# The output projection of the set-up as three fp32r products on split operands

## Chip, cores and metric
The kernel runs on the 8 cores of one Trainium2 chip, one launch, each core on its own 1024 rows of the result. The metric is the device time of the slowest core in microseconds (us).

## The reference
One layer of a graph network over 8192 nodes with 256 features. Each core needs, for its own rows, both an attention over all nodes and a state branch:

```
Wh = x @ W                                   # 8192 x 256
e  = Wh @ a_src + (Wh @ a_dst).T             # 8192 x 8192
e  = where(e > 0, e, 0.2 * e);  masked by adj
h_attn = softmax(e) @ Wh
B, C, dt = split(Wh @ W_bcdt + b_bcdt)
Asm = softmax(dt + A);  ab = Asm * B @ abp_w + abp_b
h_part, z = split((Wh * ab) @ W_hz + b_hz)           # 512 columns each
hs = (h_part * silu(z) + h_part * D) @ out_w + out_b  # 512 -> 256: the output projection
hs = hs * (1 + C @ cp_w + cp_b)
# then: gate from [h_attn, hs], feature branch, fused sum, two layer norms, residual
```

## The kernel before
The program has three parts that run one after another on every engine: `before` (the set-up), `attend` (the main loop over 64 tiles of 128 nodes) and `after` (gate, feature branch, norms). Each engine has its own list of steps, written out by hand in the order in which they run; semaphores join the lists.

In the set-up the 1024 own rows are two groups of 512 columns. A group g goes through: `project` (Wh), `dt`, `b`, softmax of dt, `abp`, `h0` (the product Wh * ab), the hidden layer `hz(g, m)` for four blocks m, each with a half z and a half h, and `out_part(g)`, the output projection, over k = 0 to 3. For a block m ScalarE makes `z_silu` and `add_D` in the tile `sz`, and VectorE makes `u_product`, that is (h + bias) * (silu(z) + D), over it. `state_block` turns the two banks of the projection into `hs`.

Most products are done with operands that are split into a high part, a copy rounded to fp32r by ScalarE, and a low part, the value less the high part, by VectorE or GpSimd; `product` (lines 122 to 131) then makes three fp32r matmuls: high by high, low weight by high, high weight by low. `out_part` (lines 378 to 385) is different before the change: one matmul in plain fp32 for each k and each of two blocks of 128 outputs, from `out_w` as loaded and from `sz`. The matmul of line 384 shows as two records in the trace.

Beside this VectorE computes `scores(h)`: 16 halves of four dot products each, one for each tile of 128 nodes (line 528). From all of them come the extremes: VectorE's reductions (lines 576 to 579), a transpose on TensorE (`turn_extremes`, line 391), a reduction (line 582), a spreading matmul (line 397), the copy of line 588 and the factors (lines 590 to 597). With these ScalarE computes three exponentials (lines 471 to 474), for which it loads a table. Then the main loop begins.

The hand-written orders around the output projection are, on TensorE (end of the list), and on VectorE (end of the list, `stt` being the multiply-add instruction):

```python
hz(1, 0), hz(1, 1), out_part(0), hz(1, 2), turn_extremes(), hz(1, 3, (0,)), spread_extremes(), hz(1, 3, (1,)), out_part(1)
...
state_0, state_1 = keep["last_steps"]
weight(0), g_low(0), state_0(), state_1(), weight(1)
```

In the main loop, for a tile t, VectorE makes `weight(t)` (line 873), ScalarE its high part `w_high(t)` (line 798), VectorE its low part `w_low(t)` (line 879), and TensorE 24 matmuls (lines 771, 772, 775). ScalarE and VectorE split the scaled features too: `g_scale`, `g_high`, `g_low`. The adjacency comes in 32 chunks of two tiles in four slots; chunk 4 is loaded when the weights of tiles 0 and 1 are made.

The eight banks of PSUM go round: a step on TensorE waits until the reader of its bank's last use is done. The projection's two banks were last those of `hz(0, 2)`; those of `hz(0, 3)` go to `hz(1, 2)`.

## Time and profile before
| | |
|---|---|
| time, median of 3 runs | 355.45 us (355.23 to 356.55) |
| the profiled execution: time | 358.48 us |
| its spans, by core | 349.5 to 356.6 us; slowest core 0 |
| busy on core 0 | TensorE 92%, VectorE 84%, ScalarE 66%, GpSimd 21% |
| mean granted TensorE clock, by core | 0.967 to 0.981 |
| output projections (line 384) on core 0 | 15.6 us in 32 records of 16 matmuls |
| DMA on core 0 | 68.5 MB, 192 GB/s over the span |

A time in the profile counts from the first instruction of its core. PE is TensorE, PEld its weight loads, DVE VectorE, ACT ScalarE, POOL GpSimd, SP SyncE; a small q behind a name is an engine's sequencer. In brackets behind an instruction stand the idle time of its engine ahead of it and what ended it. Instructions of an engine overlap a little at their ends, so a start-to-start distance is shorter than a duration. The granted clock is 1.00 at 2.4 GHz and 0.50 at 1.2 GHz.

### The profile page before, as it was taken

Reading aid. Unit: us, or ns where it says so; the run is one execution under the profiler, and the core shown is the slowest. Engines: PE = TensorE matmul, PEld = TensorE weight load, DVE = VectorE, ACT = ScalarE, POOL = GpSimd, SP = SyncE. Lnnn points to the kernel's source line nnn. Section 1 sums busy time; section 2 is a strip of 40 time slices with the busy share of each in tenths; the row PEclk is TensorE's granted clock in tenths of the full one; section 3 lists DMA queues with packets and bytes.
Section 4 is the critical chain, followed back from the end, with each engine's and each line's share of the span. In section 5 each row is a group of like instructions: output and inputs, shape, how many; then the busy total and the mean of one; then the engine's idle time right before and its main releaser. Section 6 shows DMA issues by size and latency. Waiting matters only on the chain.

```text
span 356.6 us, 6540 instructions; the slowest of 8 cores (349.5 to 356.6 us)
## 1 busy us (share of the span) xinstructions
PE 328.8 (92%) x2387; PEld 304.2 (85%) x2387; DVE 300.6 (84%) x530; ACT 235.4 (66%) x411; POOL 73.8 (21%) x66
## 2 busy tenths in 40 slices
PE   1989999998999599999999999999999999999960
PEld 0755785658999598999999999999999999999960
DVE  1478899559996596989999999999995877897985
ACT  3665461456662665769996869696856788895721
POOL 0100000002543121333314132331016101111121
PEclk9999888999999899999999999999999999999996
DMA  7994379805799999999999998997000000000001
GB/s 185 349 331 154 119 250 282 295 0 189 241 205 193 348 303 333 308 348 334 316 323 331 341 297 311 295 287 280 0 6 4 0 2 0 3 2 30 2 29 59
DMA packets 24051, 68.50 MB, mean 192 GB/s; under 512 B 2000, under 2 KB 15056, under 8 KB 18896
## 3 DMA queue, kind: packets, MB, share of 16 engines
q1 hardware_dynamic: 24016, 68.06, 60.2%
q8 instruction: 19, 0.31, 0.4%
q14 instruction: 16, 0.13, 0.1%
HBM read 67.00 MB, written 1.05 MB: 191 GB/s over the span
## 4 chain that ended last, share of the span: by engine, by line
PE 81%; DMA 7%; DVE 5%; SPq 3%; issue 2%; ACT 1%; POOLq 0%; POOL 0%; DVEq 0%; ACTq 0%
PE ps L775 14%; PE ps L771 13%; PE ps L772 13%; PE ps L128 10%; PE ps L129 9%; PE ps L130 9%; DMA ring_xt_slot<-xt_slices 5%; PE ps L384 4%; PE ps L330 2%; DMA early_xt_raw<-xt_own 2%; SPq L682 2%; DVE ring_m L873 2%; DVE ring_w_lo L879 1%; PE ps L1115 1%; PE ps L365 1%
## 5 line engine op out<-in xcount | busy, mean ns | idle before, releaser
L771 PE MATMUL ps<-ring_g_hi,ring_w_hi 128*128 128x258 f32 x504 | 125.5, 285 | 5.0 <-ACT ring_w_hi L798 5.0
L772 PE MATMUL ps<-ring_g_lo,ring_w_hi 128*128 128x258 f32 x504 | 124.8, 284 | 0.0
L771 PEld LDWEIGHTS ps<-ring_g_hi,ring_w_hi 128*128 128x128 f32 x504 | 96.3, 191 | 5.6 <-issue 5.6
L772 PEld LDWEIGHTS ps<-ring_g_lo,ring_w_hi 128*128 128x128 f32 x504 | 96.6, 192 | 0.2 <-issue 0.2
L737 POOL COPY ring_x_in<-f_all 128x2 f32<-128x2 f32 x32 | 52.6, 1650 | 169.3 <-DVE ring_g_lo L885 116.9
L873 DVE SCALAR_TENSOR_TENSOR ring_m<-he,q_all,ring_adj 128x1024 f32<-128x1024 f32 x64 | 81.8, 1278 | 5.4 <-DMA ring_adj<-adj_chunks 3.4
L879 DVE SCALAR_TENSOR_TENSOR ring_w_lo<-ring_m,ring_w_hi 128x1024 fp32r<-128x1024 f32 x64 | 77.9, 1218 | 8.5 <-ACT ring_w_hi L798 8.3
L798 ACT ACTIVATE ring_w_hi<-ring_m 128x1024 fp32r<-128x1024 f32 x64 | 67.4, 1054 | 16.7 <-DVE ring_m L873 16.4
L775 PE MATMUL ps<-ring_g_hi,ring_w_lo 128*128 128x258 f32 x504 | 70.9, 283 | 1.8 <-DVE ring_w_lo L879 1.8
L775 PEld LDWEIGHTS ps<-ring_g_hi,ring_w_lo 128*128 128x128 f32 x504 | 65.0, 189 | 2.0 <-DVE ring_w_lo L879 2.0
L783 ACT ACTIVATE ring_x_in<-ring_x_in,f_all 128x256 f32<-128x256 f32 x64 | 28.8, 497 | 14.1 <-DMA ring_x_in<-x_chunks 14.1
L792 ACT CAST ring_g_hi<-ring_x_in 128x516 fp32r<-128x516 f32 x32 | 19.8, 618 | 17.8 <-PE ps L775 17.7
L528 DVE SCALAR_TENSOR_TENSOR early_junk<-early_x_sb,early_wd 128x256 f32<-128x256 f32 x64 | 22.9, 418 | 0.0
L885 DVE TENSOR_TENSOR ring_g_lo<-ring_x_in,ring_g_hi 128x516 fp32r<-128x516 f32 x32 | 22.0, 688 | 0.0
L832 ACT ACTIVATE ring_xt_slot<-ring_xt_slot 128x1024 f32<-128x1024 f32 x16 | 16.9, 1053 | 4.3 <-DMA ring_xt_slot<-xt_slices 4.3
L1185 ACT ACTIVATE gate_v_raw<-gate_v_raw,columns_sb 128x256 f32<-128x256 f32 x32 | 17.5, 595 | 2.8 <-DVE gate_v_raw L1272 2.6
L1175 ACT ACTIVATE gate_v_raw<-ps,late_first_bias 128x256 f32<-128x256 f32 x32 | 13.4, 472 | 6.2 <-PE ps L130 6.2
L384 PE MATMUL ps<-long_sz,long_out_w 128*128 128x512 f32 x32 | 15.6, 645 | 0.0
L456 ACT ACTIVATE long_sz<-ps,columns_sb 128x512 f32<-128x512 f32 x8 | 5.5, 686 | 14.7 <-PE ps L130 14.7
L128 PE MATMUL ps<-long_h_hi,long_W_hz_hi 128*128 128x512 f32 x32 | 14.7, 459 | 0.0
L1277 DVE TENSOR_TENSOR gate_v_lo<-gate_v_raw,gate_v_high_lo 128x512 fp32r<-128x512 f32 x16 | 11.0, 687 | 4.0 <-ACT gate_v_high_lo L1187 4.0
L1057 POOL TENSOR_TENSOR gate_st<-gate_st,minus_half 128x2 f32<-128x2 f32 x8 | 5.9, 740 | 36.5 <-DVE gate_st L1266 36.5
(208 smaller groups left out, 611.3 us busy)
## 6 DMA issues: line engine op xcount, KB each, us to landing
ring_adj<-adj_chunks SPq DMA_DIRECT2D x32, 1024.0 KB, 10.9
early_x_sb<-x_chunks SPq DMA_DIRECT2D x8, 1024.0 KB, 9.0
ring_x_in<-x_chunks SPq DMA_DIRECT2D x32, 256.0 KB, 12.2
ring_xt_slot<-xt_slices SPq DMA_DIRECT2D x16, 512.0 KB, 13.3
early_xt_raw<-xt_own SPq DMA_DIRECT2D x4, 256.0 KB, 6.9
long_W_hz_raw<-W_hz SPq DMA_DIRECT2D x1, 1024.0 KB, 10.2
late_g_w_raw<-g_w SPq DMA_DIRECT2D x1, 1024.0 KB, 10.8
late_fe_w_raw<-fe_w SPq DMA_DIRECT2D x2, 512.0 KB, 18.2
```

The lines of the kernel that those rows point to most:

```text
L128: nc.tensor.matmul(out, w_hi[:, k, cols], a_hi(k), start=(k == 0), stop=False)
L129: nc.tensor.matmul(out, w_lo[:, k, cols], a_hi(k), start=False, stop=False)
L130: last = nc.tensor.matmul(out, w_hi[:, k, cols], a_lo(k), start=False, stop=(k == K - 1))
L384: last = nc.tensor.matmul(out[b], raw["out_w"][:, k, b * P:(b + 1) * P], sz[:, g, k], start=(k == 0), stop=(k == DK - 1))
L737: nc.gpsimd.tensor_copy(x_in[:, c % XS, :, F], f_all[:, c * CHUNK:(c + 1) * CHUNK]).then_inc(sem["f_column"], 1)
L771: nc.tensor.matmul(ps[:, s, 0:FE], w, g_hi[:, t % GR], start=begin, stop=False)
L772: nc.tensor.matmul(ps[:, s, 0:FE], w, g_lo[:, t % GR], start=False, stop=False)
L775: last = nc.tensor.matmul(ps[:, s, 0:FE], w_lo[:, t % WS, s * P:(s + 1) * P], g_hi[:, t % GR], start=False, stop=False)
L783: nc.scalar.activation(x_in[:, c % XS, k, 0:F], x_in[:, c % XS, k, 0:F], ACT.Copy, scale=f_all[:, t:t + 1]).then_inc(sem["g"], 1)
L798: nc.scalar.activation(w_hi[:, t % WS], m[:, t % MS], ACT.Relu).then_inc(sem["w_hi"], 1)
L873: stt(out=m[:, t % MS], in0=r_bc, scalar=q_all[:, t:t + 1], in1=a, op0=ALU.max, op1=ALU.min).then_inc(sem["m"], 1)
L879: stt(out=w_lo[:, t % WS], in0=m[:, t % MS], scalar=0.0, in1=w_hi[:, t % WS].bitcast(F32), op0=ALU.max, op1=ALU.subtract).then_inc(sem["w_ ...
```

## The change
`out_w` is split into a high part (ScalarE, one copy, behind `b_copy(0)`) and a low part (VectorE, one subtraction, `low_out`, behind `maximum(1)`). The product u is split as well, block by block: ScalarE copies it to `u_hi` (`u_high(g, m)`), VectorE subtracts (`u_low(g, m)`), in new places of their lists. `out_part` makes three fp32r matmuls where it made one in fp32, and waits for both parts of each block. `sz`, `u_hi` and `u_lo` hold one group only, so some steps of group 1 wait for group 0. The last `u_low(1, 3)` stands behind `weight(0)` in the list of the main loop. Two semaphores (`x_column`, `ahead`) are folded into others, with the counts that belong to it. The core of the diff:

```diff
@@ -63,8 +63,8 @@
-HIGH_AT = {"W": 1, "W_bcdt": 2, "W_hz": 3}
-LOW_AT = {"W": ("low_v", 1), "W_bcdt": ("low_p", 1), "W_hz": ("low_v", 3)}
+HIGH_AT = {"W": 1, "W_bcdt": 2, "W_hz": 3, "out_w": 5}
+LOW_AT = {"W": ("low_v", 1), "W_bcdt": ("low_p", 1), "W_hz": ("low_v", 3), "out_w": ("low_v", 4)}
@@ -207,9 +207,6 @@
-            if n == "out_w":
-                raw[n] = arena.place(n, [P, k, c])[:, :, :]
-                continue
@@ -224,9 +221,10 @@
+    u_hi, u_lo = long("u_hi", [P, DK, COLS], F32R), long("u_lo", [P, DK, COLS], F32R)
...
-    sz = long("sz", [P, GROUPS, DK, COLS])
+    sz = long("sz", [P, DK, COLS])
@@ -376,12 +374,19 @@
         def out_part(g):
-            pe.wait_ge(sem["in_out_w"], 16)
+            weight(pe, "out_w")
+
+            def parts(k):
+                pe.wait_ge(sem["u_hi"], g * DK + k + 1)
+                pe.wait_ge(sem["u_lo"], g * DK + k + 1)
...
-                pe.wait_ge(sem["u"], g * DK + k + 1)
+                parts(k)
...
-                    last = nc.tensor.matmul(out[b], raw["out_w"][:, k, b * P:(b + 1) * P], sz[:, g, k], start=(k == 0), stop=(k == DK - 1))
+                    cols = slice(b * P, (b + 1) * P)
+                    nc.tensor.matmul(out[b], hi["out_w"][:, k, cols], u_hi[:, k], start=(k == 0), stop=False)
+                    nc.tensor.matmul(out[b], lo["out_w"][:, k, cols], u_hi[:, k], start=False, stop=False)
+                    last = nc.tensor.matmul(out[b], hi["out_w"][:, k, cols], u_lo[:, k], start=False, stop=(k == DK - 1))
@@ -453,25 +458,35 @@
         def z_silu(g, m):
...
-            nc.scalar.activation(sz[:, g, m], made(f"hz{m}", g, 0), ACT.Silu, bias=column("b_hz", DK + m)).then_inc(sem["sz"], 1)
+            if g:
+                act.wait_ge(sem["u_lo"], (g - 1) * DK + m + 1)
+            nc.scalar.activation(sz[:, m], made(f"hz{m}", g, 0), ACT.Silu, bias=column("b_hz", DK + m)).then_inc(sem["sz"], 1)
         def add_D(g, m):
...
-            nc.scalar.activation(sz[:, g, m], sz[:, g, m], ACT.Identity, bias=column("D")).then_inc(sem["sd"], 1)
+            nc.scalar.activation(sz[:, m], sz[:, m], ACT.Identity, bias=column("D")).then_inc(sem["sd"], 1)
+
+        def u_high(g, m):
+            act.wait_ge(sem["u"], g * DK + m + 1)
+            if g:
+                act.wait_ge(sem["out_mm"], (g - 1) * DK + m + 1)
+            nc.scalar.copy(u_hi[:, m], sz[:, m]).then_inc(sem["u_hi"], 1)
...
-        high_part("W_hz", 0), dt_copy(0), wh_parts(1), high_part("W_hz", 1), softmax(0), dt_copy(1), b_copy(0), s_copy(0), softmax(1)
+        high_part("W_hz", 0), dt_copy(0), wh_parts(1), high_part("W_hz", 1), softmax(0), dt_copy(1), b_copy(0), high("out_w"), s_copy(0), softmax(1)
...
-        z_silu(0, 0), add_D(0, 0), z_silu(0, 1), add_D(0, 1), z_silu(0, 2), add_D(0, 2), z_silu(0, 3), add_D(0, 3)
-        z_silu(1, 0), add_D(1, 0), z_silu(1, 1), add_D(1, 1), z_silu(1, 2), add_D(1, 2), z_silu(1, 3), add_D(1, 3)
+        z_silu(0, 0), add_D(0, 0), z_silu(0, 1), add_D(0, 1), u_high(0, 0), z_silu(0, 2), add_D(0, 2), u_high(0, 1), z_silu(0, 3), add_D(0, 3), u_high(0, 2)
+        z_silu(1, 0), add_D(1, 0), u_high(0, 3), z_silu(1, 1), add_D(1, 1), u_high(1, 0), z_silu(1, 2), add_D(1, 2), u_high(1, 1), z_silu(1, 3), add_D(1, 3)
+        u_high(1, 2)
...
+        u_high(1, 3)
@@ -483,6 +498,10 @@
         def low_hz(k):
...
+
+        def low_out():
+            dve.wait_ge(sem["weight_hi"], HIGH_AT["out_w"])
+            nc.vector.tensor_tensor(lo["out_w"][:, :, :], raw["out_w"], hi["out_w"][:, :, :].bitcast(F32), ALU.subtract).then_inc(sem["low_v"], 1)
@@ -558,7 +577,20 @@
         def u_product(g, m):
...
-            stt(out=sz[:, g, m], in0=made(f"hz{m}", g, 1), scalar=column("b_hz", m), in1=sz[:, g, m], op0=ALU.add, op1=ALU.mult).then_inc(sem["u"], 1)
+            stt(out=sz[:, m], in0=made(f"hz{m}", g, 1), scalar=column("b_hz", m), in1=sz[:, m], op0=ALU.add, op1=ALU.mult).then_inc(sem["u"], 1)
+
+        def u_low(g, m):
+            if g:
+                dve.wait_ge(sem["out_mm"], (g - 1) * DK + m + 1)
+            low(u_lo[:, m], sz[:, m], u_hi[:, m], "u_hi", g * DK + m + 1, "u_lo")
@@ -567,10 +599,10 @@
-        low_W(), xt_low(0), wh_low(0), dt_bias(), xt_low(1), low_hz(0), maximum(0), wh_low(1), low_hz(1), c_weights(), shares(0), scores(0), ab(0), maximum(1), scores(1)
+        low_W(), xt_low(0), wh_low(0), dt_bias(), xt_low(1), low_hz(0), maximum(0), wh_low(1), low_hz(1), c_weights(), shares(0), scores(0), ab(0), maximum(1), low_out(), scores(1)
...
-        u_product(0, 0), scores(8), u_product(0, 1), scores(9), scores(10), u_product(0, 2), scores(11)
-        scores(12), u_product(0, 3), scores(13), scores(14), u_product(1, 0), scores(15)
+        u_product(0, 0), scores(8), u_low(0, 0), u_product(0, 1), scores(9), u_low(0, 1), scores(10), u_product(0, 2), scores(11), u_low(0, 2)
+        scores(12), u_product(0, 3), scores(13), u_low(0, 3), scores(14), u_product(1, 0), scores(15), u_low(1, 0)
@@ -582,7 +614,7 @@
-        u_product(1, 2)
+        u_low(1, 1), u_product(1, 2)
@@ -598,8 +630,8 @@
-        u_product(1, 3)
-        keep["last_steps"] = lambda: state_block(1, 0), lambda: state_block(1, 1)
+        u_product(1, 3), u_low(1, 2)
+        keep["last_steps"] = lambda: u_low(1, 3), lambda: state_block(1, 0), lambda: state_block(1, 1)
@@ -740,7 +772,7 @@
     def x_row(pe):
-        pe.wait_ge(sem["x_column"], FK)
+        pe.wait_ge(sem["x_slice"], SLICES + FK)
@@ -954,8 +986,8 @@
-            state_0, state_1 = keep["last_steps"]
-            weight(0), g_low(0), state_0(), state_1(), weight(1)
+            last_u, state_0, state_1 = keep["last_steps"]
+            weight(0), last_u(), g_low(0), state_0(), state_1(), weight(1)
@@ -1300,7 +1332,7 @@
-                dve.wait_ge(sem["ahead"], 1)
+                dve.wait_ge(sem["gated"], QUARTERS + 1)
```

## Rows read from the trace of the kernel before
**Rows 1.** Spans and mean granted clock of the cores.
```profile
core 0: 356.6 us, clock 0.973
core 1: 350.4 us, clock 0.969
```
**Rows 2.** TensorE's timeline, core 0: start us, us, what, idle before and releaser.
```profile
35.64 0.75 PE L128 MATMUL ps<-long_h_hi,long_W_hz_hi 128*128 128x512 f32 x1
...
67.25 0.27 PE L391 MATMUL ps<-ident,loc 128*2 128x128 f32 x1
...
68.84 0.38 PE L397 MATMUL ps<-early_both,tiny 2*128 2x2 f32 x2
...
81.49 1.23 PE L775 MATMUL ps<-ring_g_hi,ring_w_lo 128*128 128x258 f32 x8 [1.82 <-DVE ring_w_lo L879]
```
**Rows 3.** The chain of work that ended last, core 0: start us, us, what.
```profile
55.71 0.26 PE ps L129
...
56.23 8.40 PE ps L384 x16
...
65.81 0.23 PE ps L130
...
70.80 6.88 PE ps L384 x16
```
**Rows 4.** Stages of core 0: busy us (x instructions) by engine, clock, DMA share, GB/s.
```profile
60.00:64.00 4.00, 4.00 (x10) 1.62 (x8) 2.96 (x13) 0.00 (x0) 0.00 (x0) 0.81 0.92 295
...
70.70:74.00 3.30, 3.30 (x9) 1.45 (x8) 1.33 (x3) 3.29 (x6) 0.55 (x4) 1.00 0.01 5
...
82.00:90.00 8.00, 8.00 (x69) 8.00 (x69) 8.00 (x9) 5.29 (x8) 2.61 (x2) 1.00 0.70 242
```
**Rows 5.** VectorE's timeline from 62 us, core 0.
```profile
62.19 0.15 DVE L579 TENSOR_SCALAR loc<-loc 128x1 f32<-128x1 f32 x1
...
64.67 1.41 DVE L566 SCALAR_TENSOR_TENSOR hs<-ps,columns_sb,long_c 128x512 f32<-128x512 f32 x2 [1.65 <-PE ps L384]
...
69.25 0.16 DVE L588 COPY ext<-ps 128x2 f32<-128x2 f32 x1 [0.51 <-PE ps L397]
...
73.60 1.28 DVE L873 SCALAR_TENSOR_TENSOR ring_m<-he,q_all,ring_adj 128x1024 f32<-128x1024 f32 x1 [1.95 <-ACT he L474]
...
77.70 1.41 DVE L566 SCALAR_TENSOR_TENSOR hs<-ps,columns_sb,long_c 128x512 f32<-128x512 f32 x2 [2.13 <-PE ps L384]
```
**Rows 6.** ScalarE's timeline, core 0.
```profile
20.67 1.06 ACT L410 CAST long_W_hz_hi<-long_W_hz_raw 128x1024 fp32r<-128x1024 f32 x1
...
26.62 0.59 ACT L425 COPY s_bc<-ps 128x512 f32<-128x512 f32 x1 [1.03 <-PE ps L330]
...
41.05 0.62 ACT L452 CAST long_h_hi<-long_wh 128x512 fp32r<-128x512 f32 x1 [4.16 <-DVE long_wh L552]
...
70.47 1.28 ACT L471 ACT_TABLE_LOAD   x1
...
72.35 1.04 ACT L474 ACTIVATE he<-he 128x1024 f32<-128x1024 f32 x1
```
**Rows 7.** DMA issues, core 0: KB each, us to landing.
```profile
long_out_w<-out_w SPq DMA_DIRECT2D x1, 512.0 KB, 9.6
```
**Rows 8.** VectorE's timeline up to 62 us, core 0.
```profile
21.99 1.21 DVE L485 TENSOR_TENSOR long_W_hz_lo<-long_W_hz_raw,long_W_hz_hi 128x1024 fp32r<-128x1024 f32 x1
...
30.35 0.18 DVE L537 RECIPROCAL early_st<-early_st 128x4 f32<-128x4 f32 x1 [0.20 <-ACT early_e L444]
...
34.80 1.35 DVE L509 TENSOR_TENSOR long_h_lo<-long_wh,long_h_hi 128x512 fp32r<-128x512 f32 x2
...
43.36 1.29 DVE L509 TENSOR_TENSOR long_h_lo<-long_wh,long_h_hi 128x512 fp32r<-128x512 f32 x2
...
58.27 0.42 DVE L528 SCALAR_TENSOR_TENSOR early_junk<-early_x_sb,early_wd 128x256 f32<-128x256 f32 x1
```
**Rows 9.** The stage table, core 1.
```profile
82.00:90.00 8.00, 8.00 (x57) 8.00 (x56) 8.00 (x9) 5.25 (x8) 3.44 (x2) 0.79 0.75 279
```

More of the change, by code:

```diff
@@ L560, in u_product, with u_part @@
             dve.wait_ge(sem["h_mm"], g * DK + m + 1)
-            stt(out=sz[:, g, m], in0=made(f"hz{m}", g, 1), scalar=column("b_hz", m), in1=sz[:, g, m], op0=ALU.add, op1=ALU.mult).then_inc(sem["u"], 1)
+            stt(out=sz[:, m], in0=made(f"hz{m}", g, 1), scalar=column("b_hz", m), in1=sz[:, m], op0=ALU.add, op1=ALU.mult).then_inc(sem["u"], 1)
[3 more added lines that the diff above has]
+            low(u_lo[:, m], sz[:, m], u_hi[:, m], "u_hi", g * DK + m + 1, "u_lo")
+        def u_part(g, *halves):
+            for m in range(DK):
+                u_product(g, m)
+                if m:
+                    u_low(g, m - 1)
+                scores(halves[m])
+            u_low(g, DK - 1)
         def state_block(g, b):
@@ L836, in x_slice @@
                     a, b = k * SLICES // FK, (k + 1) * SLICES // FK
-                    nc.scalar.activation(xpart[:, a:b], xpart[:, a:b], ACT.Copy, accum_out=xpart[:, SLICES + k:SLICES + k + 1]).then_inc(sem["x_column"], 1)
+                    nc.scalar.activation(xpart[:, a:b], xpart[:, a:b], ACT.Copy, accum_out=xpart[:, SLICES + k:SLICES + k + 1]).then_inc(sem["x_slice"], 1)
         first_free(act)
@@ L1294, in ahead @@
             dve.wait_ge(sem["gated"], q + 1)
-            stt(out=he[:, :, cols(q)], in0=tg[:, q], scalar=0.5, in1=hs[:, :, cols(q)], op0=ALU.mult, op1=ALU.add).then_inc(sem["ahead"], 1)
+            stt(out=he[:, :, cols(q)], in0=tg[:, q], scalar=0.5, in1=hs[:, :, cols(q)], op0=ALU.mult, op1=ALU.add).then_inc(sem["gated"], 1)
         def fuse_sum(q):
```

## The prediction
> **What bounds the kernel now.** I read the spans of the cores first, then TensorE's timeline and the chain of work for the set-up, the stage table with clock and DMA, and VectorE's and ScalarE's timelines beside them. The profiled execution took 358.48 us and its slowest core 356.6 us [rows 1]; the median of the runs shown is 355.45 us. I work out a difference on core 0 of the profiled execution and take it off the median, since 2 us of launch and 1 us between executions are the same before and after.
>
> TensorE has almost no gap from 35.64 us, the first product of the hidden layer, to 77.7 us [rows 2, 3]. In the chain of work the two output projections occupy 8.40 us from 56.23 and 6.88 us from 70.80 [rows 3]; each is 8 fp32 products of 512 columns (16 records, two for one product), so 1.05 and 0.86 us a product. The difference is the clock: granted 0.81 in 60 to 64 us, 1.00 after 70.7, where it is 2.4 GHz [rows 4]. The second projection ends at 77.7 us, VectorE then makes the two state blocks (1.41 us) [rows 5], a tile of weights and its low part, and TensorE sat idle for 1.82 us until that low part at 81.49 us [rows 2]. Everything after hangs on that instant: the queues carry 5 GB/s from 70.7 us [rows 4], because the next adjacency load waits for the weight that stands behind the state blocks. So data and compute of the main loop shift together with the end of the second projection, and the change is worth what it moves that end.
>
> **Part 1, TensorE's products.** Each fp32 product becomes three fp32r products. The same kind, `product` in the hidden layer, advances by 0.26 us a matmul at clock 0.81 and by 0.23 us at 1.00 [rows 3]. First projection: 24 x 0.26 = 6.2 for 8.40, saves 2.2 us. Second: 24 x 0.23 = 5.5 for 6.88, saves 1.4 us. If the operands were there in time this would be 3.6 us.
>
> **Part 2, the split of `out_w`.** On ScalarE the high part is a copy of 1024 columns, 1.06 us. It is put ahead of `s_copy(0)`, where ScalarE idled 1.03 us before 26.62 us [rows 6]: nothing. Its data landed 9.6 us after their issue at about 7 us [rows 7] and are now wanted near 25.6: nothing. On VectorE the low part costs 1.13 us (one of the same size took 1.21, of which 0.08 overlaps the next) and is queued ahead of `scores(1)`, `shares(1)`, `scores(2)`, `ab(1)`, `h0(0)` and `h0_low(0)`. VectorE had idled 0.20 us ahead of `shares(1)` at 30.35 [rows 8] and as much ahead of `ab(1)`, so 0.73 us remain at `h0_low(0)`. TensorE's first hidden product at 35.64 started 0.15 us after the first of the pair `h0_low(0)` at 34.80 [rows 8] was done (34.80 + 0.68), so it starts some 0.65 us late. VectorE's longer idle ahead of `h0(1)` is no cover: that wait is for TensorE, which is now late itself. From there both engines run 0.65 us late.
>
> **Part 3, the split of u, group 0.** A low part is a subtraction over 512 columns: a pair took 1.29 us, of which 0.09 overlaps what follows, so 0.60 us each [rows 8]. The high part is a ScalarE copy of 512 columns, 0.62 us [rows 6]; it runs beside the four scores after each `u_product` (1.4 us), so `u_low` finds it done. `u_low(0, 3)` follows `scores(13)`, which ended at 58.27 [rows 8]: 58.27 + 0.65 + three earlier `u_low` at 0.60 = 60.7, ready at 61.4. TensorE starts the projection at 56.23 + 0.65 = 56.9 and has done the first three k at 56.9 + 18 x 0.26 = 61.6. No stall; it ends at 63.1 for 64.6, so TensorE is now 1.5 us early. ScalarE's `z_silu(0, 2)` and later ones queue behind the waits of `u_high`; between two `u_product` lie 2 us, room for a copy, a Silu and an addition. `z_silu(1, 0)` slips to about 56, and its bank is wanted again only in the last projections. I price this at nothing; what covers it are the scores, and without them it is rival (c).
>
> **Part 4, the extremes.** VectorE's last step of the extremes, at 62.19 us [rows 5], now has the low part of the weight and five `u_low` ahead: 62.19 + 0.65 + 5 x 0.60 = 65.84, ready at 66.0. Before, TensorE took the extremes up only at 67.25 [rows 2]; now it is there at 65.8 and takes them at 66.1, so the 3.65 us vanish in the slack. VectorE goes on with `u_product(1, 1)` and, no longer waiting for them (it idled 1.65 us at 64.67 [rows 5]), the state blocks of group 0: 65.9 + 0.67 + 1.33 = 67.9. Two small steps of together half a us follow, so the spreading matmul starts at about 68.55 for 68.84 [rows 2]. Then the inserted `u_low(1, 1)` and the `u_product(1, 2)` behind it end at 69.62: the copy of the extremes slips from 69.25 to 69.62 [rows 5], and the factors that ScalarE needs from about 70.05 to 70.4.
>
> **Part 5, the end.** ScalarE copies `u_high(1, 2)` from 69.75 to 70.35 and then loads the exponential's table: 70.4, as before at 70.47 [rows 6]. So the exponentials end where they did, 72.35 + 1.04 = 73.4, and VectorE starts `weight(0)` at 73.60 [rows 5]. Behind it `u_low(1, 3)` starts at 74.8 and is ready at 75.5; its high part is a copy after the last exponential, done by 74.0. TensorE took 1.96 us from the spreading matmul to the second projection [rows 2, 3]; now 68.55 + 1.96 + 18 x 0.23 = 74.65 for three k, and it waits 0.9 us. The fourth k takes 6 x 0.23 = 1.4 us and 0.2 until it can be read: 77.1 for 77.7. The `g_high(0)` that the inserted copy delays by 0.6 us is done before `g_low(0)` is reached at 75.4, and `g_low(0)` before the projection ends. So of 3.6 us on TensorE about 0.55 reach the main loop: 0.65 is paid back for the weight, and 2.4 turn into waits for VectorE and ScalarE. Forecast 355.45 - 0.55 = 354.9 us. The renamed semaphores cost nothing: same waits, same places.
>
> Bounds of the costs no row shows: low parts of 0.60 us or, by the pair of 1.35 [rows 8], 0.68, seven of them on the path: up to 0.55 more, which eats the gain. I take 0.60, as they have work queued behind them. Downward, if `u_high(1, 2)` delayed no table load, 0.5 more gain. The likeliest case alone: 354.0 to 356.0.
>
> **The rivals.** (a) TensorE sets the end after all: 0.65 - 2.2 - 1.4 = -2.9, so 352.5. For it: the chain of work is TensorE through the whole set-up. Against it: the last low part stands behind `weight(0)`, which waits for the exponentials [rows 5, 6]. 12%.
>
> (b) The clock. After the idle 1.82 us core 1 issued 57 matmuls in 82 to 90 us at mean clock 0.79, core 0 69 at 1.00 [rows 4, 9]; 12 x 8 / 69 = 1.4 us lost. The new wait of 0.9 us makes such a fall likelier. Against it: cores that later wait for adjacency absorb it. Or the 0.81, which covers the dense fp32r stretch and ends with or after the fp32 projection, is held on: in the second projection it costs 0.2 us, because the fourth k waits anyway, but 5 us of it in the main loop cost 5 x (1/0.81 - 1) = 1.2 us. Either comes to about +0.9: 356.3. 14%. On this second way the Trainium skill speaks against the change: TensorE: Matmul & The Clock Gate, section Seeing it yourself, says that a peak-current limiter takes a die to 13/16 of the clock when three of its cores run dense matmuls and holds it while the load lasts. By that rule nothing eases the load at the projections any more and 356.3 is what comes; the rows agree with its level, 0.81, but the main loop at 1.00 with TensorE busy throughout [rows 4] speaks against its being held there, which gives 354.9.
>
> (c) Slower: the hand-offs are exposed. `u_product`, `u_high`, `u_low` go from VectorE to ScalarE and back eight times between 48 and 76 us. If each costs a hand-off of 0.2 us (from the exponential's end at 73.39 to 73.60 [rows 5, 6]) and 0.15 us of longer work, it is 8 x 0.35 = 2.8 us: +2.25, 357.7. It decides once the chain is 2.4 us later than I have it. Against it: 1.4 us of scores stand between. 15%.
>
> (d) Memory. Core 0 ended 6.2 us after core 1 [rows 1] on the same work. If cores that now arrive at other times meet so once more for half of that, it is +2.5: 358. 7%.
>
> The forecast has 52%. A measurement of this kernel tells about 0.5%, 1.8 us, from no change. Faster by more: (a) and some of the forecast's edge, 0.18. Slower by more: (c) and (d), 0.22. The rest 0.60. The range 352.6 to 357.4 reaches nearly to (a) and (c) and leaves out (d).
>
> **What would show it.** In the changed kernel: 24 matmuls in 6.2 us in the first projection and no gap before its last six; the hidden layer's first product 0.65 us late; the extremes' transpose near 66.1; the table load near 70.4; a gap of 0.9 us ahead of the last six matmuls of the second projection, released by VectorE's low part; the state blocks near 77.1, and 1.8 us of idle TensorE after. Wrong would be: a gap of several us in the hidden layer of group 1, a table load after 72, a clock under 1.00 past 80 us on the slowest cores, or no gap ahead of the last k.

## The result: 0.43% slower, and the profile after

The changed kernel took 357.94 us (median), the kernel before beside it on the same chip 356.55 us. The ratio is 1.0043 with a 95% interval of [1.0022, 1.0064], some 1.5 us slower where 0.55 us faster was forecast. The time also lies above the range, which ended at 357.4. Ratios here and below leave out the executions in which a die fell to a lower clock and the time rose by over 1.5%; without them the medians here are 357.83 and 356.29 us. The 3.04 us between forecast and median are the gain that did not come (0.55), the difference of the two medians (1.39) and 1.10 by which the median of all 15 runs of the kernel before lies above that of the three shown ahead, which are the first three of them.

The profiled execution of the changed kernel, spans and granted clock, for [rows 1]:

```profile
core 0: 350.3 us, clock 0.987
core 1: 356.1 us, clock 0.980
...
core 7: 355.8 us, clock 0.982
```

The profiled execution of before that the prediction stands on had 0.967 to 0.981. Here it is 0.979 to 0.987. Where the difference lies shows in the stage table of core 0, for the kernel before and then for the changed one. The columns are as in [rows 4]: length, then the busy time of TensorE, its weight loads, VectorE, ScalarE and GpSimd, then clock, DMA share and GB/s.

```profile
50.00:54.00 4.00, 4.00 (x17) 3.32 (x16) 4.00 (x21) 1.42 (x2) 0.00 (x0) 0.81 0.96 312
54.00:58.00 4.00, 4.00 (x13) 2.60 (x12) 4.00 (x22) 1.41 (x2) 0.00 (x0) 0.81 0.97 273
```

```profile
50.00:54.00 4.00, 4.00 (x20) 3.29 (x18) 4.00 (x19) 1.91 (x4) 0.00 (x0) 1.00 0.75 225
54.00:58.00 4.00, 4.00 (x19) 3.32 (x18) 4.00 (x19) 1.91 (x4) 0.00 (x0) 1.00 0.98 296
58.00:62.00 4.00, 2.42 (x12) 1.68 (x11) 4.00 (x19) 1.90 (x4) 0.00 (x0) 1.00 0.97 265
```

The clock is 1.00 where the kernel before had 0.81, here and still at 60 to 64 us [rows 4]. VectorE is busy in all 12 of the changed kernel's 12 us, while TensorE has a gap from 58 us on. TensorE's timeline on core 0, for [rows 2, 3]:

```profile
58.06 0.39 PE L389 MATMUL ps<-long_u_lo,long_out_w_hi 128*128 128x512 f32 x1
60.04 0.47 PE L387 MATMUL ps<-long_u_hi,long_out_w_hi 128*128 128x512 f32 x1 [1.58 <-DVE long_u_lo L528]
...
64.42 0.27 PE L396 MATMUL ps<-ident,loc 128*2 128x128 f32 x1
...
66.85 0.38 PE L402 MATMUL ps<-early_both,tiny 2*128 2x2 f32 x2 [0.47 <-DVE early_both L616]
...
73.90 0.47 PE L387 MATMUL ps<-long_u_hi,long_out_w_hi 128*128 128x512 f32 x1 [1.00 <-DVE long_u_lo L528]
...
79.36 1.23 PE L807 MATMUL ps<-ring_g_hi,ring_w_lo 128*128 128x258 f32 x8 [1.82 <-DVE ring_w_lo L911]
```

TensorE waits 1.58 us for a low part in the first projection, 0.47 us for the extremes, 1.00 us for a low part in the second, each time for VectorE. The 1.82 us before the main loop's first low part are as before. VectorE and then ScalarE on core 0, for [rows 5, 6]:

```profile
63.21 0.70 DVE L528 TENSOR_TENSOR long_u_lo<-long_sz,long_u_hi 128x512 fp32r<-128x512 f32 x1
64.21 0.15 DVE L611 TENSOR_SCALAR loc<-loc 128x1 f32<-128x1 f32 x1
64.96 1.40 DVE L598 SCALAR_TENSOR_TENSOR hs<-ps,columns_sb,long_c 128x512 f32<-128x512 f32 x2
...
67.98 0.14 DVE L620 COPY ext<-ps 128x2 f32<-128x2 f32 x1
...
73.07 0.68 DVE L528 TENSOR_TENSOR long_u_lo<-long_sz,long_u_hi 128x512 fp32r<-128x512 f32 x1
75.57 1.41 DVE L598 SCALAR_TENSOR_TENSOR hs<-ps,columns_sb,long_c 128x512 f32<-128x512 f32 x2 [1.21 <-PE ps L389]
```

```profile
68.73 1.28 ACT L485 ACT_TABLE_LOAD   x1
70.61 1.05 ACT L488 ACTIVATE he<-he 128x1024 f32<-128x1024 f32 x1
```

The transpose (64.42) starts 0.06 us after the `loc` that feeds it is done (64.21 + 0.15). In [rows 2, 5] it came 4.9 us after (62.19 + 0.15 to 67.25). TensorE now takes the extremes up as soon as they are there: they set when its next steps run. The experiments are about how much slack there was before, and why. By slack I mean the time that a result lies ready before the engine that needs it gets to it.

**The measure used below.** Loads end at other times on each core, so I count the set-up from VectorE's first `ab` product (27.49 us on core 0 before, 26.91 after) to the main loop's first matmul on a low part (81.49, 79.36), and take the mean over the eight cores. I call that the interval. It was 53.57 us in the profile of before that the prediction used, and 52.43 us in the changed kernel: shorter by 1.14, in a kernel that is 1.5 us slower. The two profiles are of different clocks.

### The profile page after: what moved, and what is told of

Its sections match the earlier page's. It is cut to its first block, busy times and chain, and to the rows that moved or that the text cites. A ratio compares the mean times of both kernels' runs of the same rounds, so it can differ in the third digit from the quotient of the medians.

```text
span 356.1 us, 6608 instructions; the slowest of 8 cores (350.3 to 356.1 us)
## 1 busy us (share of the span) xinstructions
PE 324.7 (91%) x2403; PEld 304.7 (86%) x2403; DVE 306.1 (86%) x539; ACT 240.8 (68%) x420; POOL 71.7 (20%) x66
## 3 DMA queue, kind: packets, MB, share of 16 engines
HBM read 67.00 MB, written 1.05 MB: 191 GB/s over the span
## 4 chain that ended last, share of the span: by engine, by line
PE 58%; DMA 10%; DVE 5%; issue 3%; SPq 2%; ACT 1%; POOLq 0%; POOL 0%; DVEq 0%; ACTq 0%
PE ps L807 12%; PE ps L803 12%; PE ps L804 12%; DMA ring_xt_slot<-xt_slices 10%; PE ps L128 6%; PE ps L130 6%; PE ps L129 6%; DVE ring_m L905 1%; DVE ring_w_lo L911 1%; PE ps L1147 1%; SPq L724 1%; PE ps L1140 1%; DVE gate_bn L1344 1%; ACT ring_w_hi L830 1%; PE ps L1108 1%
## 5 line engine op out<-in xcount | busy, mean ns | idle before, releaser
L769 POOL COPY ring_x_in<-f_all 128x2 f32<-128x2 f32 x32 | 50.5, 1584 | 173.3 <-DVE ring_g_lo L917 119.2
L807 PE MATMUL ps<-ring_g_hi,ring_w_lo 128*128 128x258 f32 x504 | 71.7, 285 | 1.8 <-DVE ring_w_lo L911 1.8
L807 PEld LDWEIGHTS ps<-ring_g_hi,ring_w_lo 128*128 128x128 f32 x504 | 65.8, 191 | 2.0 <-DVE ring_w_lo L911 2.0
L128 PE MATMUL ps<-long_h_hi,long_W_hz_hi 128*128 128x512 f32 x32 | 13.3, 415 | 0.1
L1095 POOL TENSOR_TENSOR gate_sd<-gate_sd,minus_half 128x2 f32<-128x2 f32 x8 | 6.6, 830 | 31.3 <-DVE gate_sd L1349 31.3
L130 PE MATMUL ps<-long_h_lo,long_W_hz_hi 128*128 128x512 f32 x32 | 12.5, 391 | 0.0
```

What stands on the lines that cost most here:

```text
L128: nc.tensor.matmul(out, w_hi[:, k, cols], a_hi(k), start=(k == 0), stop=False)
L130: last = nc.tensor.matmul(out, w_hi[:, k, cols], a_lo(k), start=False, stop=(k == K - 1))
L769: nc.gpsimd.tensor_copy(x_in[:, c % XS, :, F], f_all[:, c * CHUNK:(c + 1) * CHUNK]).then_inc(sem["f_column"], 1)
L807: last = nc.tensor.matmul(ps[:, s, 0:FE], w_lo[:, t % WS, s * P:(s + 1) * P], g_hi[:, t % GR], start=False, stop=False)
```

## The experiments

Each kernel ran beside the kernel before on one chip, in five rounds; ratios are to that. The kernels came in four groups of one chip each: the first four below, the next four, the next three, the last two. The recorded expectations say "set-up" for the interval.

**1. The semaphores alone** (the other hunks of the diff left out).

```diff
-        pe.wait_ge(sem["x_column"], FK)
+        pe.wait_ge(sem["x_slice"], SLICES + FK)
...
-                dve.wait_ge(sem["ahead"], 1)
+                dve.wait_ge(sem["gated"], QUARTERS + 1)
```

> The kernel before with only the two semaphores folded into others. All theories: no difference, ratio 1.000 within 0.002, and the state blocks of group 1 at the same time after the first instruction (75.8 to 80.2 us over the cores). If it comes out near 1.004, the folded semaphores are the cause and everything else falls.

Measured: 353.99 us, ratio 0.9993 [0.9966, 1.0020]. The semaphores do nothing that the ratio shows, so I take this kernel as the kernel before in a second profile. Its interval is 50.78 us on every core (standard deviation 0.01), 2.8 us less than in the first profile. Core 0: the stage table, then TensorE's timeline, then VectorE's last step of the extremes.

```profile
50.00:54.00 4.00, 4.00 (x16) 2.82 (x15) 4.00 (x20) 1.55 (x3) 0.00 (x0) 1.00 0.81 221
54.00:58.00 4.00, 4.00 (x10) 1.71 (x9) 4.00 (x19) 0.00 (x0) 0.00 (x0) 1.00 0.96 299
```

```profile
52.51 7.03 PE L384 MATMUL ps<-long_sz,long_out_w 128*128 128x512 f32 x16
...
62.11 0.27 PE L391 MATMUL ps<-ident,loc 128*2 128x128 f32 x1
...
65.50 7.03 PE L384 MATMUL ps<-long_sz,long_out_w 128*128 128x512 f32 x16
...
76.36 1.28 PE L775 MATMUL ps<-ring_g_hi,ring_w_lo 128*128 128x258 f32 x8 [1.82 <-DVE ring_w_lo L879]
```

```profile
59.63 0.15 DVE L579 TENSOR_SCALAR loc<-loc 128x1 f32<-128x1 f32 x1
```

At clock 1.00 the first projection advances as fast as the second, and the transpose starts at 62.11, 2.33 us after `loc` is done at 59.78. In [rows 2, 5] it was 4.9 us. The change puts 3.2 us of VectorE's work ahead of `loc` (interval's start to `loc`: 34.06 us here, 37.29 changed), more than this slack.

**2. TensorE's part alone.** Three fp32r matmuls for one in fp32, on operands that are there anyway (those of the hidden layer); nothing is split, and the state branch's result is not the layer's.

```diff
-                    last = nc.tensor.matmul(out[b], raw["out_w"][:, k, b * P:(b + 1) * P], sz[:, g, k], start=(k == 0), stop=(k == DK - 1))
+                    nc.tensor.matmul(out[b], hi["W_hz"][:, k % FK, cols], h0_hi[g][:, k % FK], start=(k == 0), stop=False)
+                    nc.tensor.matmul(out[b], lo["W_hz"][:, k % FK, cols], h0_hi[g][:, k % FK], start=False, stop=False)
+                    last = nc.tensor.matmul(out[b], hi["W_hz"][:, k % FK, cols], h0_lo[g][:, k % FK], start=False, stop=(k == DK - 1))
```

> The kernel before (semaphores folded) with both output projections as 24 fp32r matmuls each, but on operands that are there already (the hidden layer's weights and input, so the state branch is not the right one); no split of u or of out_w. It takes the TensorE part of the change alone. My set-up arithmetic: first projection 8.40 to 6.2, second 6.88 to 5.5, main loop starts 3 to 3.6 us earlier. Theory Set-up (what the set-up gains the kernel gains): ratio 0.990 to 0.992. Theory Loop (the first third of the main loop takes back what the set-up gives, because its loads are late there): ratio 0.996 to 1.002, with more TensorE idle between 20 and 80 us after the loop's first low part.

Measured: 350.98 us, 0.9889 [0.9854, 0.9924]; interval 47.92, that is 2.86 less than in experiment 1.

```profile
62.31 0.27 PE L394 MATMUL ps<-ident,loc 128*2 128x128 f32 x1
...
75.16 1.23 PE L778 MATMUL ps<-ring_g_hi,ring_w_lo 128*128 128x258 f32 x8 [1.60 <-DVE ring_w_lo L882]
```

The faster products are worth twice 1.4 us, which is Part 1's price at clock 1.00; the 3 to 3.6 us expected had the first projection at 0.81. The main loop takes nothing of it back: 2.86 us are 0.8%, inside the interval of the ratio.

**3. The splits alone.** All of ScalarE's and VectorE's work of the change with its waits, but TensorE keeps one fp32 product of the weight as loaded and `u_hi`; the low part of u is made and not used, so the output lacks it. The weight is loaded a second time for it.

```diff
-                    nc.tensor.matmul(out[b], hi["out_w"][:, k, cols], u_hi[:, k], start=(k == 0), stop=False)
-                    nc.tensor.matmul(out[b], lo["out_w"][:, k, cols], u_hi[:, k], start=False, stop=False)
-                    last = nc.tensor.matmul(out[b], hi["out_w"][:, k, cols], u_lo[:, k], start=False, stop=(k == DK - 1))
+                    last = nc.tensor.matmul(out[b], raw_out[:, k, cols], u_hi[:, k].bitcast(F32), start=(k == 0), stop=(k == DK - 1))
```

> The changed kernel with all splits, waits and orders kept, but the projections as one fp32 matmul per k and block on the high part of u (its low part is made and waited for, and not used) and on a second copy of out_w. It takes the VectorE and ScalarE part of the change alone. Set-up arithmetic: first hidden product 0.65 us late, second projection 6.9 instead of 5.5 us, so the main loop starts 0.5 to 1.5 us later than in the kernel before. Theory Set-up: ratio 1.002 to 1.004. Theory Loop: the ratio does not follow the loop's start; 1.003 to 1.008 if entering the loop from splits is what costs.

Measured: 355.72 us, 1.0040 [1.0010, 1.0070]; interval 52.77, +1.99.

```profile
65.46 0.27 PE L397 MATMUL ps<-ident,loc 128*2 128x128 f32 x1
...
69.52 7.19 PE L390 MATMUL ps<-long_u_hi,early_raw_out 128*128 128x512 f32 x16
```

The splits cost 1.99 us and the products give 2.86, yet together they came to +1.65. The 1.99 us are also more than the 0.5 to 1.5 expected. With the splits in place the faster products give back only 0.34 us: `weight(0)` starts 44.95 us after the interval's start with either product, and the 0.34 us come after it, where the slower second projection ends later.

**4. The gap before the main loop filled.** 14 matmuls into unused columns, in the 1.82 us in which TensorE waits for the low part, on top of experiment 1.

```diff
+            if begin:
+                for s in range(14):
+                    nc.tensor.matmul(ps[:, s % STRIPS, FE:COLS], w_hi[:, 0, s % STRIPS * P:(s % STRIPS + 1) * P], g_hi[:, 0, 0:COLS - FE], start=False, stop=False)
```

> The kernel before (semaphores folded) with 14 unused matmuls of 254 columns in the 1.8 us in which TensorE waits for the first low part of the weights; nothing else waits for them. In the profile of before 4 of 8 cores fell to 1.2 GHz after that gap, in the changed kernel 1 of 8; and cores that fell had fewer late loads afterwards (loop length 160.1 to 162.2 us from tile 0 to tile 63, others 160.5 to 166.3). Theory Clock (the changed kernel is slower because it loses the fall that keeps early loads and products apart): here no core falls, mean clock rises, and the time rises like the changed kernel's, ratio 1.003 to 1.006. Theory Loop without clock: ratio 0.998 to 1.001.

Measured: 354.24 us, 0.9985 [0.9954, 1.0016]. The stage table of core 5, in experiment 1 and then here:

```profile
78.00:82.00 4.00, 4.00 (x23) 4.00 (x22) 4.00 (x5) 2.55 (x4) 1.86 (x1) 0.57 0.75 291
```

```profile
78.00:82.00 4.00, 4.00 (x36) 4.00 (x35) 4.00 (x5) 2.93 (x5) 2.25 (x1) 1.00 0.88 266
```

In experiment 1 six of eight cores fell to 0.50 for a few us after the gap; here none did, and the time is the same to 0.3% (some 1 us). So avoiding the fall does not slow the kernel to the 1.003 to 1.006 that Theory Clock expected. What a fall costs is too small to measure this way, as is the 0.9 us of the prediction's rival (b). That a core which loses matmuls at 80 us waits less for its adjacency later would explain it; that was not tested.

**5. The changed kernel again, on another chip.** No edit.

> The changed kernel itself, on the same chip as the kernel before and the three below. I measure the set-up from VectorE's first ab product to TensorE's first matmul on a low part of the weights: 50.8 us in the kernel before at clock 1.00 (sems_only), 53.6 in the profile on which the prediction rests (clock 0.81 for 16 us), 52.4 in the profile of the changed kernel. Theory Slack (at full clock TensorE is 2.8 us earlier, so the added VectorE and ScalarE work is on the path): 52.4 again, ratio 1.0045. Rival Chip (the difference was one between chips or runs): ratio 1.000 to 1.002.

Measured: 356.33 us for 355.82 before, 1.0023 [0.9997, 1.0049]. On this chip every core was at 0.81 for some 8 to 16 us of the set-up, and the interval is 52.48 us all the same (52.43 at 1.00): the changed kernel's set-up does not follow TensorE's clock. The kernel before's does (experiments 1 and 9), so the change should cost less where the clock is lower. The ratio alone shows neither that nor the opposite: its interval holds the 1.0045 of Theory Slack and the 1.000 to 1.002 of Rival Chip.

**6. The weight's low part on GpSimd**, which is idle then, in the changed kernel.

```diff
         keep["x_ones"]()
+        low("out_w").then_inc(sem["low_p"], 1)
...
-        low_W(), ... ab(0), maximum(1), low_out(), scores(1)
+        low_W(), ... ab(0), maximum(1), scores(1)
```

> The changed kernel with the low part of out_w made by GpSimd, which has nothing to do then, and not by VectorE. Theory Slack: the first hidden product starts 0.65 us earlier and so does all behind it: set-up 51.8 us, ratio to the kernel before 1.003. Rival Contention (GpSimd's subtraction slows VectorE beside it): set-up 52.2 to 53, ratio as the changed kernel's.

Measured: 355.25 us, 0.9993 [0.9964, 1.0022]; interval 52.13, 0.35 less than experiment 5. The first hidden product is back at 8.14 us (8.79 with the low part on VectorE), but of these 0.65 us VectorE's `loc` keeps 0.36 and the end 0.35: VectorE's wait for TensorE ahead of `h0(1)` takes the rest (on core 0 it is 0.59 us long in experiment 5, 0.92 here; VectorE's start behind it differs by some 0.35 us between the two and not by 0.65). So Part 2's refusal to count that wait as cover was partly wrong, and so was the expected 51.8.

**7. Another order**, same work on the same engines: the state blocks of group 0 and `u_low(1, 1)` behind what the extremes need, `u_high(1, 3)` ahead of the last exponential, `u_low(1, 3)` ahead of `weight(0)`.

```diff
-        u_product(1, 1), state_block(0, 0), state_block(0, 1)
+        u_product(1, 1)
...
-        u_low(1, 1), u_product(1, 2)
+        u_product(1, 2), state_block(0, 0), state_block(0, 1)
...
-        u_product(1, 3), u_low(1, 2)
+        u_low(1, 1), u_product(1, 3), u_low(1, 2), u_low(1, 3)
...
-            weight(0), last_u(), g_low(0), state_0(), state_1(), weight(1)
+            weight(0), g_low(0), state_0(), state_1(), weight(1)
```

> The changed kernel with the same instructions in another order at the end of the set-up: on VectorE the reductions of the extremes ahead of the state blocks of group 0, u_product(1, 2) ahead of them too, the last three low parts together ahead of weight(0); on ScalarE u_high(1, 2) ahead of z_silu(1, 3) and u_high(1, 3) ahead of the longest exponential. Theory Slack (the order of VectorE's and ScalarE's added work sets the end): set-up 50.9 us, 1.5 us less, ratio 1.000. Rival (the amount of work sets it, not the order): set-up 52.0 to 52.4, ratio 1.004.

Measured: 354.44 us, 0.9980 [0.9952, 1.0009]; interval 51.13, 1.35 less than experiment 5. VectorE on core 0:

```profile
63.23 0.15 DVE L610 TENSOR_SCALAR loc<-loc 128x1 f32<-128x1 f32 x1
65.33 1.39 DVE L597 SCALAR_TENSOR_TENSOR hs<-ps,columns_sb,long_c 128x512 f32<-128x512 f32 x2
66.65 0.14 DVE L619 COPY ext<-ps 128x2 f32<-128x2 f32 x1
...
71.48 1.28 DVE L904 SCALAR_TENSOR_TENSOR ring_m<-he,q_all,ring_adj 128x1024 f32<-128x1024 f32 x1 [0.52 <-ACT he L488]
73.38 1.41 DVE L597 SCALAR_TENSOR_TENSOR hs<-ps,columns_sb,long_c 128x512 f32<-128x512 f32 x2
```

`weight(0)` starts 0.44 us later than in experiment 5, the last low part no longer stands behind it, and from `weight(0)` to the state blocks of group 1 are 1.90 us in place of 3.69 (means over the cores). By the interval the order made most of the loss: 1.35 of 1.65 us. The ratios of experiments 5 and 7 point the same way, but their intervals overlap.

**8. All low parts of u but the last on GpSimd too.**

```diff
+        for g, m in [(0, 0), (0, 1), (0, 2), (0, 3), (1, 0), (1, 1), (1, 2)]:
+            pool.wait_ge(sem["u_hi"], g * DK + m + 1)
...
+            nc.gpsimd.tensor_tensor(u_lo[:, m], sz[:, m], u_hi[:, m].bitcast(F32), ALU.subtract).then_inc(sem["u_lo"], 1)
```

> The changed kernel with the low part of out_w and seven of the eight low parts of u made by GpSimd; only that of the last block stays on VectorE. A subtraction of 256 columns took GpSimd 0.71 us in the set-up, so I take 1.4 us for 512. Theory Slack: VectorE is as early as in the kernel before, TensorE sets the pace with its 24 fp32r matmuls, set-up 48.5 to 49.5 us (pe_only had 47.9), ratio 0.994. Rival Contention: VectorE's dot products beside it slow down by some tenths each, set-up 50.5 to 52, ratio 0.999 to 1.004.

Measured: 358.03 us, 1.0066 [1.0037, 1.0096]; interval 54.61: worse by 2.1. GpSimd's and then VectorE's timeline on core 0:

```profile
49.39 1.45 POOL L293 TENSOR_TENSOR long_u_lo<-long_sz,long_u_hi 128x512 fp32r<-128x512 f32 x1 [1.69 <-ACT long_u_hi L480]
```

```profile
49.27 0.41 DVE L553 SCALAR_TENSOR_TENSOR early_junk<-early_x_sb,early_wd 128x256 f32<-128x256 f32 x1
...
49.61 1.51 DVE L553 SCALAR_TENSOR_TENSOR early_junk<-early_x_sb,early_wd 128x256 f32<-128x256 f32 x1
```

The product that starts while GpSimd subtracts takes 1.51 us instead of 0.41. VectorE loses 1.1 us to a subtraction that costs it 0.6 itself. Both expectations failed here: Slack had 48.5 to 49.5 us, Contention some tenths a product and 50.5 to 52.

**9. The kernel before again**, on a third chip, to have its set-up at the lower clock twice. No edit.

> The kernel before itself: a second profile of it and a control of the measure. Ratio 1.000 within 0.002. Theory Slack: set-up 50.8 us on cores at clock 1.00, up to 53.6 on cores at 0.81 from 48 to 64 us, while the changed kernel has 52.4 to 52.5 in both cases.

Measured: 356.54 us, 0.9990 [0.9956, 1.0024]; interval 52.55 with a standard deviation of 0.70 over the cores. Core 0: the stage table, the transpose, the `loc`.

```profile
50.00:54.00 4.00, 4.00 (x16) 3.08 (x16) 4.00 (x20) 1.86 (x3) 0.00 (x0) 0.81 0.78 246
54.00:58.00 4.00, 4.00 (x10) 1.77 (x9) 4.00 (x19) 0.00 (x0) 0.00 (x0) 0.96 1.01 299
```

```profile
63.37 0.27 PE L391 MATMUL ps<-ident,loc 128*2 128x128 f32 x1
```

```profile
59.62 0.15 DVE L579 TENSOR_SCALAR loc<-loc 128x1 f32<-128x1 f32 x1
```

VectorE is where it was in experiment 1, to 0.01 us, TensorE 1.26 us later: slack 3.60 us for 2.33. Within this one execution the four cores with 0.81 for some 8 us have intervals of 51.83 to 52.03, the four with some 15 us 53.17 to 53.24. With the first profile that is the same work at three clocks of its set-up, with mean intervals of 50.78, 52.55 and 53.57.

**10. Only group 1 split**, group 0 in fp32 as before, the weight's low part on GpSimd. Nothing of u then stands ahead of `loc`.

```diff
+                    if g == 0:
+                        last = nc.tensor.matmul(out[b], raw_out[:, k, cols], sz[0][:, k], start=(k == 0), stop=(k == DK - 1))
...
-        u_product(1, 1), state_block(0, 0), state_block(0, 1)
+        u_product(1, 1), u_low(1, 0), state_block(0, 0), state_block(0, 1)
...
-        u_product(1, 3)
+        u_product(1, 3), u_low(1, 1), u_low(1, 2), u_low(1, 3)
```

> Only the second projection as three fp32r matmuls; the first stays fp32 (from a second copy of out_w). Low part of out_w by GpSimd, four low parts of u by VectorE, three of them behind the factors and ahead of weight(0). Theory Slack: VectorE's extremes come as early as in the kernel before (at clock 1.00), the gain is the second projection's 1.4 us less what the two copies delay the last exponential and the last k; set-up 49.7 us at clock 1.00 for 50.8, ratio 0.997. Rival (any split of u lands on the path): set-up 51.5 to 52.5, ratio 1.002 to 1.005.

Measured: 356.02 us, 0.9986 [0.9951, 1.0021]; interval 51.89, 0.66 less than experiment 9; `loc` at 34.05, as before. Expected were 49.7 for 50.8 us at clock 1.00, a gain of 1.1; this chip had stretches of 0.81 in both kernels, so only the differences compare. The rest is lost in ScalarE's queue:

```profile
67.36 1.28 ACT L491 ACT_TABLE_LOAD   x1
69.24 1.12 ACT L481 CAST long_u_hi<-long_sz 128x512 fp32r<-128x512 f32 x2
70.27 1.05 ACT L495 ACTIVATE he<-he 128x1024 f32<-128x1024 f32 x1
```

Two copies stand between the table and the last exponential, and `weight(0)` starts 4.32 us after the table load in place of 3.13.

**11. Both improvements together:** the order of 7, the weight's low part on GpSimd as in 6.

```diff
+        low("out_w").then_inc(sem["low_p"], 1)
...
-        low_W(), ... ab(0), maximum(1), low_out(), scores(1)
+        low_W(), ... ab(0), maximum(1), scores(1)
```

> The reordered kernel with the low part of out_w made by GpSimd. Theory Slack: 51.1 less 0.35 us (what the same move gave without the reorder) = 50.8 us, ratio 0.997 where the reordered one had 0.998, and no better than the kernel before at clock 1.00, since four low parts of group 0 still stand ahead of the extremes.

Measured: 353.84 us for 356.37 before, 0.9929 [0.9900, 0.9957]; interval 50.77, 1.78 less than the kernel before's 52.55 on this chip (experiment 9). The interval is as expected (50.8). The ratio is better than the 0.997 expected, which reckoned with the kernel before at clock 1.00; 1.78 us are 0.5%, inside its interval.

**12 and 13. The changed kernel and that of experiment 11, together on a fourth chip.** No edit.

> The changed kernel once more, to see its ratio against the clock of the chip in the set-up. Theory Slack: set-up 52.4 to 52.5 us whatever the clock; its distance to the kernel before follows the mean clock of the kernel before in the timed runs: ratio 1.004 to 1.006 if that is 0.983 (no 0.81 stretch), 0.999 to 1.003 if it is 0.977.

> The kernel with both moves once more. Theory Slack: set-up 50.8 us whatever the clock, 1.65 us less than the changed kernel, so its ratio to the kernel before is 0.0045 below that of the changed kernel beside it: 0.999 to 1.001 at mean clock 0.983, 0.993 to 0.998 at 0.977. Rival Chance (0.9929 was an outlier of one chip): no steady distance to the changed kernel.

Measured: the change 355.76 us for 354.07 before, 1.0046 [1.0022, 1.0070], interval 52.44; the kernel of experiment 11, "the better version" below, 353.98 us, 0.9983 [0.9963, 1.0003], interval 50.64. The clock was 1.00 in the set-up of both. The two ratios' intervals don't touch: the better version beats the change. Over the kernel before it is 0.7% faster on the chip of experiment 11 and not to be told from it here, as the two intervals say: 50.64 and 50.78 at clock 1.00, 50.77 and 52.55 at 0.81.

| kernel | clock in set-up | to `loc` | to transpose | to `weight(0)` | interval |
|---|---|---|---|---|---|
| before, first profile | 0.81 for long | 34.19 | 39.25 | 45.67 | 53.57 |
| before, again (9) | 0.81 for less | 34.04 | 38.22 | 44.65 | 52.55 |
| before, semaphores (1) | 1.00 | 34.06 | 36.54 | 42.89 | 50.78 |
| changed | 1.00 | 37.29 | 37.50 | 44.94 | 52.43 |
| changed, again (5) | 0.81 for less | 37.30 | 37.73 | 45.00 | 52.48 |
| TensorE's part (2) | 1.00 | 34.04 | 35.09 | 41.44 | 47.92 |
| splits (3) | 1.00 | 37.30 | 37.68 | 44.95 | 52.77 |
| better version (13) | 1.00 | 36.94 | 37.15 | 44.95 | 50.64 |

All in us from VectorE's first `ab` product, starts, means over eight cores.

## Why the prediction was wrong

**The step that failed** is the first one, "I work out a difference on core 0 of the profiled execution and take it off the median". That execution was not one of the median's kind. It took 358.48 us where the median was 355.45, and its TensorE ran at 0.81 for most of 48 to 64 us. The prediction named both facts and priced the first projection with the second, but did not ask whether they hold for the median. A difference worked out on it holds only for set-ups at that clock, since the two sides of the race follow different clocks: TensorE's share shrinks at 1.00, VectorE's doesn't. What it decided was "so the 3.65 us vanish in the slack" of Part 4. The table shows the same 3.2 us of VectorE's work meeting three sizes of slack. From the first profile's transpose (39.25) the change comes 1.75 us earlier, from that at clock 1.00 (36.54) it comes 0.96 us later. These 2.71 us are nearly the whole difference (2.79) between a gain of 1.14 and a loss of 1.65, because what follows the transpose is the same from either: from transpose to `ext` +1.5 us (the state blocks and `u_low(1, 1)` ahead of it), from there to `weight(0)` -0.5, from `weight(0)` to the end -0.4.

With the measured distances the sum at 1.00 reads: the extremes 0.96 late, 1.56 more until they are copied, less 0.47 and 0.40, is +1.65 us or +0.47%. Measured were +0.43% and +0.46% where the clock was 1.00 in the changed kernel's set-up.

**Point by point.** To compare the steps with the forecast, I add 0.58 us to the changed kernel's times on core 0 (the difference in the start of the interval):

| step | forecast | measured + 0.58 |
|---|---|---|
| last step of the extremes starts | 65.84 | 64.79 |
| transpose | 66.1 | 65.00 |
| spreading matmul | 68.55 | 67.43 |
| copy of the extremes | 69.62 | 68.56 |
| table load | 70.4 | 69.31 |
| wait before the last k | 0.9 long | 1.00 long |
| second projection read by the state blocks | 77.1 | 76.15 |
| main loop's first low part | 80.9 | 79.94 |

- Part 1: right as a price. 0.23 us a matmul, 1.4 us a projection at 1.00. Its 2.2 us for the first projection exist only at 0.81; at 1.00 the chain of work of experiment 1 has 6.87 us for it, where [rows 3] had 8.40, and it could give 1.4.
- Part 2: 0.64 us later at the first hidden product for 0.65, right. But only 0.35 of it last (experiment 6).
- Part 3: "No stall" was wrong. 1.58 us of TensorE's idle stand ahead of the last k, released by `u_low(0, 3)`. Again the clock: TensorE had done three k at 58.9 (58.06 + 0.23 + 0.58) where the forecast had 61.6, 2.7 us earlier, and the low part was ready only 0.9 us earlier, at 60.5 for 61.4. That wait costs nothing by itself, as the next thing TensorE needs is `loc`.
- Part 4: the mechanism was right and 1.05 us too slow on core 0. `loc` came 2.60 us later and not 3.65. Of the 1.05 us, 0.63 were in core 0's 62.19 already: two longer waits for the slow TensorE ahead of and in `h0(1)` (34.69 us from the start of the interval to `loc`, 34.06 in experiment 1). Another 0.3 is the low part of the weight, of whose 0.65 only 0.36 last to `loc` (experiment 6). The rest is that five low parts of u cost 0.58 each and not 0.60 (36.95 in experiment 6 against 34.04 in experiment 9).
- Part 5: right in its distances, all 0.95 to 1.1 us early by what Part 4 carries: the wait is 1.00 us, the state blocks follow, 1.82 us of idle after. The semaphores cost nothing (experiment 1).

On the profile the prediction was made from, the change is thus worth 1.55 us on core 0 and 1.14 on the mean, not 0.55. That error went the other way and hid nothing; against the median's kind of execution the sign was wrong.

**The rivals.** (a) TensorE does not set the end: its part alone gives 2.86 us, and 0.34 with the splits in place. (b) The clock: a fall after the gap became no likelier. It came on one, three and three of eight cores in the three profiles of the changed kernel, and on four, six and three in those of the kernel before (first, experiments 1 and 9). And 0.81 was never held into the main loop: on no core of any profile does it last past 70 us. The Trainium skill, TensorE: Matmul & The Clock Gate, section Seeing it yourself, has the limiter hold 13/16 while three cores of a die run dense matmuls. The level agrees; the holding does not, and here the measurement decides: where 0.81 came it ended after 22 us at most, with TensorE still busy, and all eight cores begin the main loop without it; in experiments 1 to 4, 12 and 13 it did not come at all. (c) The slower side came, at two thirds of its price and by another road: not hand-offs of 0.35 us eight times, but five low parts ahead of the extremes. Its point, a chain 2.4 us later than I had it, was never reached; what changed was what it raced against. (d) Memory was not tested by itself, but nothing points to it: 1.65 us of loss are already there at the main loop's first matmul on a low part.

**What stays open.** Why some executions get 0.81 in the set-up and others 1.00 was not found. It went with the chip: every kernel profiled on the chips of experiments 1 to 4 and 12 to 13 had 1.00, where the kernel before averaged 0.983 over its runs, and every one on the chips of 5 to 8 and 9 to 11 had stretches of 0.81 on six or all eight cores, where it averaged 0.977 and 0.978. Nor does a profile show the kernel before among the runs of the first result. That its set-up ran at 1.00 there is inferred from the changed kernel, whose profile has 1.00 and whose runs in that ratio average 0.983; a loss of 1.5 us fits it too.

## What to carry to other kernels

Ahead of taking a difference from a profile to the median, compare the execution's time with the median and its clock stage by stage: if it is slower by more than the effect looked for, redo every race between TensorE and another engine with TensorE's durations at full clock, which a stretch of the same trace has (here 6.88 for 8.40 us). Cover that exists only because TensorE is slow is no cover. And when work is added to an engine that has a short chain to serve, put it behind that chain: the same instructions in another order gave 1.35 of the 1.65 us back (experiment 7, by the interval).

## What the runs showed of the hardware

- VectorE waited out a whole GpSimd instruction. A VectorE product of two operands in SBUF, started 0.22 us after GpSimd's 1.45 us subtraction, went from 0.41 to 1.51 us and ended 0.28 us after it. The Trainium skill, SBUF — State Buffer, section SBUF: two separate sides, states such an exclusive lock for a VectorE operation with two SBUF inputs against a GpSimd operation that reads SBUF; the trace agrees. GpSimd's 2.36 us subtraction of the weight (experiment 6, from 26.32 us on core 0) did almost no harm: VectorE spent part of it in a wait for TensorE, its two instructions that read PSUM kept their 0.69 and 0.68 us, and one product grew from 0.41 to 0.54 us.
- An fp32 product of 512 columns takes 0.86 us at full clock (6.88 us for eight), three fp32r products 0.69: the exact format costs a quarter more than three products of the split one, before the splitting is paid.
- The granted clock in the same instructions of one kernel was 1.00 on some chips and 0.81 on others, worth up to 2.8 us of the interval in a 354 us kernel (50.78 against 53.57 us).
